# A causal mask moved from TensorE into VectorE's maximum, in a macaron layer with FP4 feed-forwards

**Profile.** How to read it: one execution, slowest core, us unless ns; L and a number is a source line. 1 busy time by engine, 2 the same in 40 slices (tenths; PEclk the granted TensorE clock), 3 DMA queues, 4 the chain that set the end, 5 groups by cost and what they waited for, 6 DMA issues and landing times.

```text
span 280.2 us, 5209 instructions
## 1 busy us (share of the span) xinstructions
PE 239.4 (85%) x1431; PEld 181.1 (65%) x1431; DVE 224.5 (80%) x566; ACT 183.7 (66%) x417; POOL 209.1 (75%) x280
## 2 busy tenths in 40 slices
PE   0028689999999899999999999978699899899995
PEld 0014457776877678877877667864377567667684
DVE  1986999999999967536867987568999898988884
ACT  2546686777867565765577987964748658756562
POOL 6687888978879997625658699636787988996682
PEclk9999999999999999999999999999889999999999
DMA  6900000000000000000000000000000110110103
GB/s 149 255 1 0 1 2 2 0 1 0 0 0 2 0 1 2 0 0 4 1 2 1 1 2 0 2 1 1 0 0 4 37 37 2 40 37 2 37 0 112
DMA packets 7422, 5.21 MB, mean 19 GB/s; under 512 B 294, under 2 KB 6630, under 8 KB 7398
## 3 DMA queue, kind: packets, MB, share of 16 engines
q1 hardware_dynamic: 7398, 4.93, 6.4%
HBM read 2.83 MB, written 2.10 MB: 18 GB/s over the span
## 4 chain that ended last, share of the span: by engine, by line
PE 34%; POOL 21%; DVE 17%; issue 17%; ACT 6%; POOLq 0%; DVEq 0%; ACTq 0%
PE b_d L1239 8%; PE b_g L1190 4%; PE b_s L1280 4%; POOL hq L500 4%; PE b_u L1198 4%; PE b_g L1306 3%; DVE hid L901 3%; POOL x_sum L469 2%; POOL xq L474 2%; PE b_g L1214 2%; POOL h_v L481 2%; DVE h_ngrid L952 2%; DVE ffn_norm_stats L870 2%; PE b_d L1235 2%; POOL late_xq L474 2%
## 5 line engine op out<-in xcount | busy, mean ns | idle before, releaser
L1190 PE MATMUL b_g<-wguT,xqT 128*128 128x352 f32 x128 | 46.2, 483 | 8.4 <-ACT hqT L682 4.5
L1239 PE MATMUL b_d<-wdT,hqT 128*128 128x128 f32 x372 | 50.5, 277 | 0.8 <-ACT hqT L682 0.7
L481 POOL TENSOR_TENSOR h_v<-hid,h_inv 128x704 f32<-128x704 f32 x31 | 43.0, 1387 | 10.6 <-DVE h_inv L923 10.3
L500 POOL TENSOR_TENSOR hq<-h_ngrid,h_nscale 128x352 f32<-128x352 f32 x63 | 48.7, 793 | 2.7 <-DVE h_ngrid L952 2.3
L1239 PEld LDWEIGHTS b_d<-wdT,hqT 128*128 128x128 f32 x372 | 45.8, 191 | 3.7 <-ACT hqT L682 0.8
L1198 PE MATMUL b_u<-wguT,xqT 128*128 128x352 f32 x128 | 46.1, 484 | 0.8 <-DVE hid L901 0.7
L682 ACT ACTIVATE hqT<-b_g 128x384 f32<-128x384 f32 x64 | 27.8, 488 | 13.4 <-PE b_g L1214 13.4
L1190 PEld LDWEIGHTS b_g<-wguT,xqT 128*128 128x128 f32 x128 | 22.4, 193 | 21.2 <-ACT hqT L682 7.3
L901 DVE TENSOR_TENSOR hid<-sg,b_u 128x704 f32<-128x704 f32 x32 | 27.7, 867 | 7.8 <-PE b_u L1198 6.7
L1198 PEld LDWEIGHTS b_u<-wguT,xqT 128*128 128x128 f32 x128 | 24.1, 198 | 14.7 <-DVE hid L901 3.3
L614 ACT ACTIVATE xn<-resid,ffn_norm_nmean_rstd,ffn_norm_rstd 128x128 f32<-128x128 f32 (+1 forms) x64 | 27.0, 487 | 8.4 <-POOL ffn_norm_nmean_rstd L447 8.4
(11 more groups left out here) (120 smaller groups left out, 479.2 us busy)
## 6 DMA issues: line engine op xcount, KB each, us to landing
out<-resid SPq DMA_DIRECT2D x7, 256.0 KB, 2.3
resid<-L_attn_x SPq DMA_DIRECT2D x2, 256.0 KB, 4.4
w_gate_raw<-L_ffn_w_gate SPq DMA_DIRECT2D x1, 176.0 KB
w_up_raw<-L_ffn_w_up SPq DMA_DIRECT2D x1, 176.0 KB
w_down_raw<-L_ffn_w_down SPq DMA_DIRECT2D x1, 176.0 KB, 6.1
out<-resid SPq DMA_DIRECT2D x1, 128.0 KB, 1.9
out<-resid SPq DMA_DIRECT2D x2, 64.0 KB, 1.6
qkv_raw<-L_attn_W_q SPq DMA_DIRECT2D x1, 64.0 KB, 8.5
```

Of the source, the lines that this page charges most:

```text
L481: g.tensor_tensor(h_v4[:, j, :].rearrange("p (n k) -> p n k", k=BLOCK), hid[:, j, :, :].rearrange("p t (n k) -> p (t n) k", k=BLOCK), h_in ...
L500: g.tensor_tensor(hq[:, j, t, 0:F].rearrange("p (n k) -> p n k", k=BLOCK), h_ngrid[:, j, t * F:(t + 1) * F].rearrange("p (n k) -> p n k", ...
L1190: last = t_.matmul(b_g[:, t, 0:F], xqT[:, par, c * P:(c + 1) * P], wguT[:, 0, :], start=True, stop=True)
L1239: last = t_.matmul(at, hqT[0:r, t, c * P:(c + 1) * P], wdT[0:r, c, :], start=not start and not before_last and c == 0, stop=(c == FC - 1))
```

**Starting point.**

- time, median of 3: 281.46 us
- the profiled execution: 282.55 us, of it 280.2 us span
- PE (TensorE) busy: 239.4 us, 85%
- DVE (VectorE) busy: 224.5 us, 80%
- POOL (GpSimd) busy: 209.1 us, 75%
- ACT (ScalarE) busy: 183.7 us, 66%
- granted TensorE clock, mean: 0.994

**Task.**

```python
x = x + 0.5 * ffn(layernorm(x), w_gate, w_up, w_down)     # FP4-rounded operands, 352 hidden
x = x + attention(layernorm(x), W_q, W_k, W_v)
x = x + 0.5 * ffn(layernorm(x), w_gate, w_up, w_down)

def attention(x, W_q, W_k, W_v):
    q, k, v = x @ W_q, x @ W_k, x @ W_v
    scores = einsum('bqd,bkd->bqk', q, k) / sqrt(128)
    scores = where(triu(ones, k=1), -inf, scores)
    return einsum('bqk,bkd->bqd', softmax(scores), v)
```

**Change tried.** The score product gets the negated sign through its scaled weights. A tile `above` of 512 columns holds zeros and, in its last 128 columns, 3.0e38 above the diagonal. One VectorE instruction adds it to the negated scores, writes the sum to `masked` in SBUF and takes the minimum, which is the negated maximum of the masked scores. The exponential reads `masked` with scale -1. The score bank is free for TensorE after this instruction, and VectorE waits for the exponential of two blocks before, which frees `masked` and `nmax`. The bf16 identity and mask tiles and their making are gone.

```diff
+        above = sb("above", [P, T * P])
+        masked = sb("masked", [P, 2, T * P])
...
-            g.memset(ident_b[:, :], 0.0).then_inc(s_const, 1)
-            g.memset(causal[:, :], 0.0).then_inc(s_const, 1)
+            g.memset(above[:, :], 0.0).then_inc(s_const, 1)
...
-            g.affine_select(out=causal[:, :], in_=causal[:, :], compare_op=ALU.is_ge, fill=-3.0e38, base=0,
                             pattern=[[-1, P]], channel_multiplier=1).then_inc(s_const, 1)
+            g.affine_select(out=above[:, (T - 1) * P:], in_=above[:, (T - 1) * P:], compare_op=ALU.is_ge, fill=3.0e38,
+                            base=0, pattern=[[-1, P]], channel_multiplier=1).then_inc(s_const, 1)
...
                 elif bank == "scores":
-                    act.wait_ge(s_exp, 4 * B)
+                    act.wait_ge(s_nmax, 4 * B)
...
-                    s.activation(w_qk[:, :], b_d[:, 0:P], ACT.Copy, scale=float(D) ** -0.5).then_inc(s_qkc, 1)
+                    s.activation(w_qk[:, :], b_d[:, 0:P], ACT.Copy, scale=-float(D) ** -0.5).then_inc(s_qkc, 1)
...
-                        s.activation(probs[:, i % 2, 0:w], b_s[:, i % 2, 0:w], ACT.Exp, bias=nmax[:, i:i + 1],
+                        s.activation(probs[:, i % 2, 0:w], masked[:, i % 2, 0:w], ACT.Exp, bias=nmax[:, i:i + 1], scale=-1.0,
                                      accum_out=rowsum[:, k % 2, i:i + 1]).then_inc(s_exp, 1)
...
                         dve.wait_ge(s_sc, n + 1)
-                        if k > 0:
-                            dve.wait_ge(s_exp, n - 3)
+                        if k > 0 or i >= 2:
+                            dve.wait_ge(s_exp, n - 1)
...
-                        v.tensor_reduce(nmax[:, i:i + 1], b_s[:, i % 2, 0:(i + 1) * P], AX.X, ALU.max,
-                                        negate=True).then_inc(s_nmax, 1)
+                        v.tensor_tensor_reduce(masked[:, i % 2, 0:(i + 1) * P], b_s[:, i % 2, 0:(i + 1) * P],
+                                               above[:, (T - 1 - i) * P:], 1.0, 3.0e38, ALU.add, ALU.min,
+                                               nmax[:, i:i + 1]).then_inc(s_nmax, 1)
...
                 if not first:
-                    pe.wait_ge(s_exp, n - 1)
+                    pe.wait_ge(s_nmax, n - 1)
                 w = (i + 1) * P
-                t_.matmul(b_s[:, i % 2, 0:w], aqT[:, par, i * P:(i + 1) * P], anT[:, par, 0:w], start=True, stop=False)
-                t_.matmul(b_s[:, i % 2, i * P:w], ident_b[:, :], causal[:, :], start=False,
+                t_.matmul(b_s[:, i % 2, 0:w], aqT[:, par, i * P:(i + 1) * P], anT[:, par, 0:w], start=True,
                           stop=True).then_inc(s_sc, 1)
```

More of the change, by code:

```diff
@@ L59, in macaron_kernel @@
         ident = sb("ident", [P, P])
-        ident_b = sb("ident_b", [P, P], BF16)
-        causal = sb("causal", [P, P], BF16)
+        above = sb("above", [P, T * P])
         minus_half = sb("minus_half", [P, T])
@@ L401, in _ @@
             g.memset(ident[:, :], 0.0).then_inc(s_const, 1)
-            g.memset(ident_b[:, :], 0.0).then_inc(s_const, 1)
-            g.memset(causal[:, :], 0.0).then_inc(s_const, 1)
+            g.memset(above[:, :], 0.0).then_inc(s_const, 1)
             g.memset(hq[:, :, :, F:], 0.0).then_inc(s_const, 1)
[L405 to L408, removed]
-            g.affine_select(out=causal[:, :], in_=causal[:, :], compare_op=ALU.is_ge, fill=-3.0e38, base=0,
+            pool.wait_ge(s_const, 7)
+            g.affine_select(out=ident[:, :], in_=ident[:, :], compare_op=ALU.not_equal, fill=1.0, base=0,
                             pattern=[[-1, P]], channel_multiplier=1).then_inc(s_const, 1)
+            g.affine_select(out=above[:, (T - 1) * P:], in_=above[:, (T - 1) * P:], compare_op=ALU.is_ge, fill=3.0e38,
+                            base=0, pattern=[[-1, P]], channel_multiplier=1).then_inc(s_const, 1)
             def w_quotient(m):
@@ L1073, in att_step @@
                         dve.wait_ge(s_sc, n + 1)
-                        if k > 0:
-                            dve.wait_ge(s_exp, n - 3)
+                        if k > 0 or i >= 2:
+                            dve.wait_ge(s_exp, n - 1)
                         if i == 1 and seq(k + 2):
                             dve.wait_ge(att_norm.s_stats, b + 3)
-                        v.tensor_reduce(nmax[:, i:i + 1], b_s[:, i % 2, 0:(i + 1) * P], AX.X, ALU.max,
-                                        negate=True).then_inc(s_nmax, 1)
+                        if k == 0 and i == 0:
+                            dve.wait_ge(s_const, 9)
+                        v.tensor_tensor_reduce(masked[:, i % 2, 0:(i + 1) * P], b_s[:, i % 2, 0:(i + 1) * P],
+                                               above[:, (T - 1 - i) * P:], 1.0, 3.0e38, ALU.add, ALU.min,
+                                               nmax[:, i:i + 1]).then_inc(s_nmax, 1)
                     elif i == 1 and seq(k + 2):
@@ L1134, in _ @@
             t_ = nc.tensor
-            pe.wait_ge(s_const, 11)
+            pe.wait_ge(s_const, 9)
             def w_transpose(m):
```

**Outcome.** The kernel needs nearly the same time, 0.31% less.

The changed kernel takes 281.19 us (median of 22 runs, 280.47 to 281.96), the kernel before 282.0 us in the runs beside it: a ratio of 0.9969, with a 95% interval of 0.9957 to 0.9981. It is 0.9 us faster (0.0031 x 282.0), between 0.5 and 1.2 us.

What follows compares the result with a forecast made beforehand. The prediction took TensorE as the limit in the attention stage's first part, with GpSimd, VectorE and ScalarE sharing the next 24 us. 1.2 + 0.4 - 0.3 = 1.3 us off 281.46 gave 280.2 us, 8 times in 10 between 277.8 and 283.2.

Steps and rivals of the forecast that it cites:

- early release of the score bank: Attention stage, TensorE: bank free after the maximum, so the score product slips into the 1.3 us exponential wait; 0.4 us gained.
- The product, 0.06 us each and 1.2 us in all: Attention stage, TensorE: 32 pipelined mask products removed at 0.06 us each, 1.9 us in all, of which 1.2 us counted.
- two thirds of 1.9: Share of TensorE's 1.9 us counted, since from about 151 to 172 us the chain runs mostly over GpSimd's normalisation.
- the 1.3 us of the products that the prediction read: TensorE's score products wait for exponentials 1.3 us in the stretch (0.3 and 1.0).
- The fused instruction 0.05 us longer than the reduction: VectorE, attention: 341 ns against 292 on 128 columns, 0.05 us x 32 = 1.6 us, with free time on VectorE.
- The strongest way to slower: Fused instruction takes twice the reduction's time, VectorE becomes the limit, about 284.5 us; slower by over 1% given 0.17.
- The exponential from SBUF "about the same": Attention stage: the exponential reads SBUF instead of PSUM and takes about the same time.
- the 0.3 us that had been charged: Charge to the end time for the added VectorE work and the exponential reading SBUF: 0.3 us.
- GpSimd's normalisation, "which the change does not touch": Attention stage, about 151 to 172 us: the chain runs mostly over this GpSimd work, said to be untouched.
- forecast of 1.3 us: Whole kernel: total gain, 1.2 + 0.4 - 0.3 = 1.3 us.

**Why the prediction was partly right and partly wrong.**

The main cause of the measured gain is the mask product that left TensorE. With a product of zeros put back and all else of the change kept, the kernel took 281.63 us, a ratio of 0.9996 (0.9979 to 1.0014) to before, against 0.9969 for the change as it is. The gain stayed below the forecast because the early release of the score bank brought nothing measurable, and because the new timing let a VectorE instruction hold up a GpSimd instruction, which took back 0.5 us.

The attention stage is measured here in one profiled execution of each kernel, from TensorE's residual products ahead of the first scores to the first gate products of the second feed-forward; its first part ends at its fourth query projection. It took 73.18 us before and 72.83 us in the changed kernel.

- **The product, 0.06 us each and 1.2 us in all: right in size, in part by luck.** A sequence's period fell from 7.98 to 7.68 us where TensorE is full, 0.075 us a product. With the exponential of the changed kernel reading PSUM again and the release behind it, so that the product gone and the fused instruction are what is left of the change, and no GpSimd instruction is long, the stage was 72.04 us, 1.14 us shorter. That is under half of 32 x 0.075 = 2.4 us, where the prediction counted two thirds of 1.9: a price too low and a share too high cancelled. The product's row says 0.22 us; the distance between starts was the right kind of price.
- **The early release of the score bank, 0.4 us: wrong.** The first part of the stage is 30.68 us with it and 30.70 us with the release put back. The prediction itself named the reason, that the transposes behind the scores wait for the same exponential, and counted the gain all the same. The wait changed its owner: the score products' weight loads had waited 3.8 us for exponentials, beside the 1.3 us of the products that the prediction read, and now those of the transposes wait 2.9 us. What the release is worth in the later sequences no run isolates: with the product of zeros put back, the kernel has the early release and the longer exponentials, and its stage is 73.26 us against 73.18 before, where the longer exponentials alone cost 0.29 us (below), so some 0.2 us cannot be excluded.
- **The fused instruction 0.05 us longer than the reduction: wrong, but free.** It takes 688 and 292 ns on 512 and 128 columns, the reduction's 690 and 292; the accumulator read adds 83 ns. With the mask product left out of the kernel before and nothing put in its place, the first part was 30.61 us; with the fused instruction, and the exponential reading PSUM, 30.62. The strongest way to slower, a fused instruction of twice the reduction's time, did not come about.
- **The exponential from SBUF "about the same": wrong.** It takes 718 ns and not 684 on 512 columns, 402 and not 378 on 128. With the release put back behind the exponential, the changed kernel has a stage of 72.33 us when the exponential reads SBUF and of 72.04 when it reads PSUM, so this costs 0.29 us. That is about the 0.3 us that had been charged for the fused instruction and the exponential together, by luck, since the charge was worked out from the fused instruction.
- **GpSimd's normalisation, "which the change does not touch": the step that cost most.** The prediction put the change's effect on it at nothing. The change brought VectorE's subtraction `x_ngrid` to within 0.01 us ahead of GpSimd's `att_norm_rstd`, which then took 1.55 us and not 1.02; the next GpSimd instruction began 1.69 us after it and not 1.17, as it does in the kernel with the release put back. Against the same kernel with the release put back, where the subtraction comes 0.16 us behind GpSimd's start, the stage is longer by 0.50 us (72.83 against 72.33). A second pair agrees: the kernel before with the product left out has the long instruction too, and from the fourth query projection on it takes 0.47 us more (41.89 against 41.42) than the kernel with the fused instruction and the exponential reading PSUM, which has not. With the subtraction moved behind the next maximum the changed kernel's stage is 72.17 us and its ratio to before 0.9941; but the move shifts other meetings of the two engines as well, so the 0.50 and 0.47 us are the better price. The profile's own chain of the changed kernel runs over ScalarE and TensorE at this place, so the price rests on the pairs of runs.

The Trainium skill, page "SBUF — State Buffer", section "SBUF: two separate sides", states a mechanism for this: VectorE and GpSimd share a pair of SBUF ports under an exclusive lock, which a VectorE instruction with two SBUF inputs takes against a GpSimd instruction that reads SBUF, and the one that starts first has it for its whole length. The trace agrees where VectorE started first (1.55 us for 1.02 on GpSimd), and where GpSimd's `x_v` on 128x512 started first (1.24 us for 0.69 on VectorE, in the kernel with the move). It does not agree where `att_norm_rstd`, on 128x4, started first: a subtraction that began 0.11 us into its 1.02 us still took 0.68 us, and there the measurement decides.

In the stage the sum is -1.14 for the product, +0.29 for the exponential, and +0.50 for the collision together with whatever the early release is worth: -0.35 us, which is 72.83 - 73.18. Against this the forecast of 1.3 us was too much by the 0.4 us of the release and by the 0.5 us of the collision.

That the whole time fell by 0.9 us, closer to the forecast than the stage, is luck. The mean span is 279.37 us over the 22 runs of the changed kernel and 279.72 over 29 runs of the kernel before, 0.35 us less (with a standard error of 0.15); the mean time beyond the span is 1.78 against 2.26 us, 0.48 us less. Those 0.48 us were not foreseen, and they are the larger half of the gain. By medians they go with the mask product: three kernels that issue it have a median of 2.02 to 2.08 us beyond the span, five that don't 1.76 to 1.79. The mean of before is raised further by 11 of its 29 runs, with 2.47 us or more; the kernel with the product of zeros has no such run among its 12, and a mean of 1.97. What the chip does in that time no trace shows, so why the product matters there stays open.

It also stays open what all sets the 0.1 us that let the subtraction start before GpSimd's instruction in two kernels and after it in the others. In the changed kernel the early release is enough to decide it, since with the release alone put back the meeting is gone; but the kernel before with the product left out has the meeting with the late release.

**What to carry to other kernels.**

Price a pipelined matmul by the distance between starts, and only in the stretch where TensorE is full; a bank freed earlier brought nothing where the next instruction of the same engine waits for the same event. After any change of timing, look for single instructions of VectorE and GpSimd that got longer than their own kind: two of them that read SBUF can meet by a shift of 0.1 us, and one such meeting took 0.5 of the 1.1 us won here. Look for meetings that were there already, too: the kernel before had one (1.57 us for 1.06), and moving an instruction out of one meeting can put it into another. When a gain is smaller than the part that should have brought it, measure the stage from mark to mark rather than the whole time, since loads at the start shift everything behind them.

**What the runs showed of the hardware that was not expected.**

- A VectorE subtraction on 128x512 with both operands in SBUF held a GpSimd instruction on 128x4 for 0.53 us when it started 0.01 us ahead; started 0.11 us behind it, neither got longer (1.02 and 0.68 us). Behind a GpSimd instruction on 128x512 that had started 0.37 us earlier, the subtraction itself took 1.24 us and not 0.69.
- The fused VectorE instruction, which reads PSUM and SBUF and writes SBUF, runs at the time of a plain reduction from PSUM (688 and 690 ns on 512 columns).
- ScalarE's exponential is 24 to 34 ns slower from SBUF than from PSUM (402 against 378 ns, 718 against 684).
- Kernels with the mask product, or one of zeros in its place, spend some 0.3 us more beyond the profile's span (medians 2.02 to 2.08 against 1.76 to 1.79 us in kernels without), for a reason not found.
